# A transformer block on Trainium2: the next batch's layer norm spread over the attention pipeline, tile by tile, and a GpSimd pivot step put ahead of its second half

## The chip, the cores and the metric

One core of one Trainium2 chip. The metric is the time of one execution on the device in microseconds (us); of the kernel before three runs are shown, median 2677.41 us.

## What is computed

For 8 batches of 512 tokens and 576 channels, all in fp32 (the names are the reference's):

```python
ada = silu(c) @ W_ada + b_ada                       # six vectors of 576 per batch
h = layernorm(x) * (1 + scale_msa) + shift_msa
qkv = h @ W_qkv + b_qkv                             # 16 heads of 36
x = x + gate_msa * (softmax(q k.T * 36**-0.5) @ v @ W_proj + b_proj)
h = layernorm(x) * (1 + scale_mlp) + shift_mlp
x = x + gate_mlp * (gelu(h @ W_fc1 + b_fc1) @ W_fc2 + b_fc2)
U, _ = qr(P)                                        # P is 576 x 64
R = expm(skew(silu(cond) @ W.T + b))                # one 64 x 64 rotation per batch
x = x + ((x @ U) @ R - x @ U) @ U.T
```

## The kernel before

The program has three parts: one that loads and splits the weights, the attention stage (all 8 batches), and the MLP stage with the rotation. Operands are split in two parts, high and remainder (`_his` on ScalarE, `_los` on VectorE), and each product is made from the parts; so every result of TensorE is read by both engines.

The attention stage is a pipeline of slots written out by hand. A batch has 64 slots, four for each head. In slot n each engine does its share for a fixed list of things, in the order of its own function `slot`; the engines are tied by semaphores alone, so a slot is no common moment. TensorE in slot n multiplies the scores for the row maximum of slot n + 10, those for the exponentials of slot n + 2, then the unit of work planned for the slot, then the two value products of slot n (lines 1052 and 1053, `values`), which wait for VectorE's remainder `plo` of slot n. VectorE in slot n takes the row maximum of slot n + 9 (line 868), `plo` of slot n (line 875), reads an output if n % 4 is 2 (lines 883 and 886), and then serves the units that TensorE ended in earlier slots.

`FIRST_SLOT` (line 83) is the plan of units: `v` and `qk` tiles of the projections (two slots, or one), `tr` and `p` (transposition and projection of the previous batch's output), `ln` 0 to 4 in slots 41 to 45, `el` (a pivot row of a 64 x 64 elimination, broadcast by a matmul, line 1003) and `rv`. All units take turns in two PSUM banks; a unit waits in `g_free` until the last reader of the unit two before it is done. The elimination, part of the QR, is a chain over all batches with 16 pivots in each: TensorE broadcasts the row of pivot h in `BROADCAST_SLOT`, VectorE copies it a slot later (`take_row`, line 856), GpSimd does the step (`cholesky_step`, lines 582 to 593, or from batch 4 on `sign_step`, lines 620 to 635) in slot 4h + 3, and the next broadcast waits for it.

The layer norm of the next batch goes through the tile buffer `xln` (4 tiles of 128 tokens). `load_x` (line 242, GpSimd's queue, slot 32) brings all four tiles with one DMA; before it `load_next_x` waits for the stores of all four tiles of the batch before (`x1_out`), since `add_x` (lines 673 and 675) keeps the residual sum in the same buffer. `statistics` (lines 249 and 252, VectorE) measures tile n - 36 in slots 36 to 39. `invert` (lines 258 and 260, GpSimd, slot 39) computes the four inverse deviations at once; in GpSimd's slot it stands ahead of the pivot step. `normalise` (line 265, VectorE) takes two tiles each in slots 40 and 41. `transpose_x` (line 940, TensorE) transposes one of five column tiles in each of slots 41 to 45; `modulate` (line 813, VectorE, in the bank) follows one slot later, ScalarE's copy `hT_his` (lines 706 to 709) and VectorE's remainder `hT_los` (line 821) two slots later. The last lines of VectorE's `slot`:

```python
for u in units(b, ENDS_AT.get(n - DVE_LAG - 1, [])):
    if u[0] == "ln":
        hT_los(b, u[1])
if STAT_SLOT <= n < STAT_SLOT + TT and has_next(b):
    statistics(dve, b + 1, n - STAT_SLOT)
```

The last batch has no next input, so none of this stands in it.

## Time and profile before

| what | value |
|---|---|
| runs | 2680.6, 2677.41, 2676.99 us |
| profiled execution, its time | 2683.11 us |
| its span, on the page | 2681.5 us |
| TensorE, VectorE, ScalarE, GpSimd busy | 2365.1, 1428.6, 1098.9, 766.5 us |
| weights and preparation | to about 81 us |
| attention stage | about 81 to 1470 us |
| mean granted TensorE clock | 0.944 |

Busy times are sums over an engine's instructions in one profiled execution; engines work side by side, so they don't add up to the span. An idle time is told with the instruction that ended it. In the rows PE is TensorE, DVE VectorE, ACT ScalarE, POOL GpSimd; PEclk is the granted clock of TensorE as a share of 2.4 GHz.

### The profile page before, as it was taken

How to read it: one execution, taken by the hardware profiler on the slowest of the kernel's cores; microseconds unless marked ns; L12 is line 12 of the kernel's file. 1: busy time of each engine (PE TensorE's matmuls, PEld its weight loads, DVE VectorE, ACT ScalarE, POOL GpSimd, SP SyncE). 2: the span in 40 equal slices, each digit the busy share in tenths (PEclk: the TensorE clock that was granted, in tenths of full speed). 3: DMA queues.
4: the chain of work that ended last, by engine and by line, in shares of the span. 5: the costliest groups of instructions: out<-in, count | busy, mean ns of one | idle time of the engine just before them, and what ended most of it. 6: DMA issues, size and time to landing. Idle time of an engine off the chain costs nothing. (4 is left out here: it accounts for less than half of the span.)

```text
span 2681.5 us, 49135 instructions
## 1 busy us (share of the span) xinstructions
PE 2365.1 (88%) x15081; PEld 2036.1 (76%) x15081; DVE 1428.6 (53%) x2994; ACT 1098.9 (41%) x2362; POOL 766.5 (29%) x1547
## 2 busy tenths in 40 slices
PE   6698988988889789898997468999999999999998
PEld 1466756756667577576774457999999999999998
DVE  3577676676776767767776473333333333333332
ACT  2265555555555555555655122222222222222221
POOL 1033333343434344334445481111111111111110
PEclk9798999989999899899998688999999999999998
DMA  7122222231322222222221241010101010110100
GB/s 227 38 75 72 56 81 70 64 91 51 88 68 59 72 73 85 70 55 80 72 71 54 70 129 40 28 39 28 39 27 39 28 39 31 35 37 30 36 26 27
DMA packets 99893, 160.53 MB, mean 60 GB/s; under 512 B 23296, under 2 KB 43872, under 8 KB 99616
## 3 DMA queue, kind: packets, MB, share of 16 engines
q1 hardware_dynamic: 86752, 110.35, 14.4%
q0 software_dynamic: 11856, 46.60, 5.3%
q8 instruction: 143, 2.34, 0.4%
q14 instruction: 118, 0.97, 0.1%
q10 hardware_dynamic: 1024, 0.26, 0.0%
HBM read 80.10 MB, written 20.16 MB: 37 GB/s over the span
## 5 line engine op out<-in xcount | busy, mean ns | idle before, releaser
L1653 PE MATMUL bank<-h2T,w 128*128 128x256 f32 x4032 | 531.0, 283 | 9.7 <-issue 6.9
L1653 PEld LDWEIGHTS bank<-h2T,w 128*128 128x128 f32 x4032 | 508.0, 191 | 11.3 <-issue 8.1
L1562 DVE TENSOR_TENSOR glo<-bank,ghi 128x256 fp32r<-128x256 f32 x288 | 122.2, 424 | 688.5 <-ACT bank L1529 688.5
L1666 PE MATMUL bank<-w,ghi 128*128 128x288 f32 x2304 | 476.5, 298 | 0.4
L1528 ACT ACTIVATE ghi<-bank,b 128x256 fp32r<-128x256 f32 x288 | 136.4, 474 | 689.4 <-PE bank L1653 689.4
L875 DVE TENSOR_TENSOR plo<-pf,phi 128x512 fp32r<-128x512 f32 x512 | 365.3, 713 | 89.0 <-ACT pf L744 86.1
L868 DVE TENSOR_REDUCE negm<-bank 128x1 f32<-128x512 f32 x512 | 349.3, 683 | 108.9 <-PE bank L1025 103.6
L1666 PEld LDWEIGHTS bank<-w,ghi 128*128 128x128 f32 x2304 | 367.2, 189 | 2.4 <-DVE x2T L1572 2.0
L741 ACT ACTIVATE phi<-bank 128x512 fp32r<-128x512 f32 x512 | 307.6, 601 | 94.5 <-PE bank L1041 58.8
L1666 PE MATMUL bank<-w,glo 128*128 128x288 f32 x1152 | 340.8, 296 | 0.0
L744 ACT ACTIVATE pf<-bank 128x512 f32<-128x512 f32 x512 | 310.0, 605 | 0.2 <-DVE plo L875 0.2
L960 PE MATMUL bank<-hT,wqk 128*128 128x512 f32 x1008 | 261.5, 399 | 2.9 <-DVE hT L821 2.9
L1052 PE MATMUL bank<-phi,vv 128*73 128x512 f32 x512 | 227.2, 444 | 36.2 <-DVE plo L875 35.4
L1025 PE MATMUL bank<-ks,qs 108*128 108x512 f32 x512 | 235.4, 460 | 18.0 <-issue 11.8
L1041 PE MATMUL bank<-qs,ks 109*128 109x512 f32 x512 | 218.7, 427 | 19.3 <-ACT pf L744 13.0
L960 PEld LDWEIGHTS bank<-hT,wqk 128*128 128x128 f32 x1008 | 192.1, 191 | 47.6 <-DVE hT L821 3.3
L1666 PEld LDWEIGHTS bank<-w,glo 128*128 128x128 f32 x1152 | 216.4, 188 | 0.0
L1053 PE MATMUL bank<-plo,vv 128*73 128x512 f32 x512 | 211.3, 413 | 0.0
L948 PEld LDWEIGHTS bank<-wv,hT 128*128 128x128 f32 x896 | 135.4, 198 | 35.4 <-DVE qklo L833 19.9
L948 PE MATMUL bank<-wv,hT 128*128 128x288 f32 x896 | 147.8, 309 | 11.1 <-DVE qklo L833 10.3
L1502 POOL TENSOR_TENSOR xs<-xs,x2T 128x288 f32<-128x288 f32 x64 | 49.5, 807 | 360.5 <-DVE x2T L1572 360.5
L1025 PEld LDWEIGHTS bank<-ks,qs 108*128 108x128 f32 x512 | 102.2, 200 | 64.7 <-issue 27.0
(222 smaller groups left out, 3300.4 us busy)
## 6 DMA issues: line engine op xcount, KB each, us to landing
xln<-x POOLq DMA_DIRECT2D x16, 1152.0 KB, 6.7
qs<-qkhi SPq DMA_DIRECT2D x192, 72.0 KB
ks<-qkhi SPq DMA_DIRECT2D x192, 72.0 KB
wst<-w_fc POOLq DMA_DIRECT2D x34, 288.0 KB, 3.1
x_d<-xln POOLq DMA_DIRECT2D x32, 288.0 KB, 2.5
xa<-x_d SPq DMA_DIRECT2D x32, 288.0 KB, 2.7
xs<-x_d SPq DMA_DIRECT2D x16, 576.0 KB, 4.0
out<-xs SPq DMA_DIRECT2D x16, 576.0 KB, 2.9
```

Source lines behind the costliest of these rows:

```text
L741: act.activation(phi[PBUF[n]][:, :], S[n % 2][:, :], ACT.Exp, scale=SCALE).then_inc(exp_hi, 1)
L744: act.activation(pf[n % 2][:, :], S[n % 2][:, :], ACT.Exp, scale=SCALE).then_inc(exp_f, 1)
L868: dve.tensor_reduce(negm[m // TT % 2][:, m % TT:m % TT + 1], M[m % 2][:, :], AX.X, ALU.max, negate=True).then_inc(m_read, 1)
L875: dve.tensor_tensor(plo[PBUF[n]][:, :], pf[n % 2][:, :], f32(phi[PBUF[n]][:, :]), ALU.subtract).then_inc(p_lo, 1)
L948: mm = pe.matmul(G[g_bank(it, u)][:, 0:HALF], hT[0:rows, a, tt * PAR:(tt + 1) * PAR], wv[0:rows, w, half * HALF:(half + 1) * HALF], start= ...
L960: mm = pe.matmul(G[g_bank(it, u)][:, :], wqk[0:rows, w, t * PAR:(t + 1) * PAR], hT[0:rows, a, :], start=first, stop=last)
L1025: pe.matmul(M[m % 2][:, :], qs[h % RING][0:STACK, qt * PAR:(qt + 1) * PAR], ks[h % RING][0:STACK, :], start=True, stop=True).then_inc(m_fu ...
L1041: pe.matmul(S[m % 2][:, :], ks[h % RING][:, kt * PAR:(kt + 1) * PAR], qs[h % RING][:, :], start=True, stop=True).then_inc(s_full, 1)
L1052: pe.matmul(O[0:2 * HD + 1, :], v, phi[PBUF[n]][:, :], start=(kt == 0), stop=False)
L1053: pe.matmul(O[0:2 * HD + 1, :], v, plo[PBUF[n]][:, :], start=False, stop=(kt == TT - 1)).then_inc(pv, 1)
L1653: mm = pe.matmul(F[ft % 2][:, 0:CH], w1[0:rows, w, ft * PAR:(ft + 1) * PAR], h[0:rows, a, :], start=(i == 0), stop=(i == len(FULL_PASSES) ...
L1666: mm = pe.matmul(Y[2 * tt + half][:, 0:HALF], g[ft % 2][:, span], w2[:, ft, w, half * HALF:(half + 1) * HALF], start=(ft == 0 and i == 0), ...
```

## The change

- `load_x` takes a tile and issues a DMA for it alone; there are a semaphore `x_in` and one `x1_out` per tile, so the load of a tile waits for that tile's store only. The four loads stand in GpSimd's slots 16, 23, 27 and 33.
- Statistics of the four tiles in slots 20, 27, 31 and 36; inverse deviations in two parts, tiles 0 to 2 in slot 33 and tile 3 in slot 37; normalising in slots 34, 35, 37 and 39.
- In GpSimd's slot the pivot step now stands ahead of `invert` and the loads, and step 9 moves from slot 39 to 38. (`invert` itself leaves slot 39.)
- `modulate` moves into the slot of its transposition, `hT_his` and `hT_los` to the slot after it.
- The broadcast of row 0 moves from slot 1 to 2, that of row 11 from slot 47 to 46.

```diff
--- before.py
+++ after.py
@@ -86,18 +86,21 @@
               (43, ("ln", 2)), (44, ("ln", 3)), (45, ("ln", 4)), (48, ("qk", 0)), (50, ("v", 0, 0)), (52, ("qk", 1)),
               (54, ("v", 0, 1)), (57, ("v", 0, 2)), (59, ("qk", 2)), (61, ("v", 0, 3)), (10, ("rv", 0)), (18, ("rv", 1)), (30, ("rv", 2)), (56, ("rv", 3))]
 RV = 4
-BROADCAST_SLOT = {h: TT * h + 1 for h in range(HEADS)} | {10: 40, 11: 47}
+BROADCAST_SLOT = {h: TT * h + 1 for h in range(HEADS)} | {0: 2, 10: 40, 11: 46}
 FIRST_SLOT = sorted(FIRST_SLOT + [(_n, ("el", _h)) for _h, _n in BROADCAST_SLOT.items()], key=lambda at: (at[0], at[1][0] != "el"))
 IN_ONE_SLOT = [("v", 1, 2), ("v", 1, 3), ("p", 0, 1), ("p", 1, 0), ("p", 2, 0), ("p", 2, 1)]
 TR_SLOT = [_n for _n, _u in FIRST_SLOT if _u[0] == "tr"]
 assert all(_n % TT == TT - 1 for _n in TR_SLOT)
 MAX_LEAD = 10
-STAT_SLOT, INVERT_SLOT, NORM_SLOT = 36, 39, 40
-LOAD_SLOT, RESIDUAL_SLOT = 32, 48
+LOAD_AT = {16: 0, 23: 1, 27: 2, 33: 3}
+STAT_AT = {20: 0, 27: 1, 31: 2, 36: 3}
+INVERT_AT = {33: (0, 3), 37: (3, 4)}
+LN_NORM_AT = {34: 0, 35: 1, 37: 2, 39: 3}
+RESIDUAL_SLOT = 48
 EARLY = 5
 EARLY_SLOT = 28
 ACT_LAG, DVE_LAG = 1, 1
-ELIM_SLOT = {TT * _h: _h for _h in range(HEADS)}
+STEP_SLOT = {(38 if _h == 9 else TT * _h + 3): _h for _h in range(HEADS)}
 
 
 def shift(unit):
@@ -213,7 +216,8 @@
         mv = sb(attn, "mv", [PAR, TT, 2])
         rstd = sb(attn, "rstd", [PAR, 2, TT])
         mhalf = sb(attn, "mhalf", [PAR, TT])
-        x_in, st_done, mv_done = sem("x_in"), sem("st_done"), sem("mv_done")
+        x_in = [sem(f"x_in{i}") for i in range(TT)]
+        st_done, mv_done = sem("st_done"), sem("mv_done")
         rstd_step, ln_norm = sem("rstd_step"), sem("ln_norm")
         stages = ExitStack()
         cond = sb(stages, "cond", [PAR, KT + 1, BATCH])
@@ -237,31 +241,32 @@
 
         xb = x.rearrange("b (t p) c -> b p t c", p=PAR)
 
-        def load_x(engine, b):
-
-            engine.dma_start(xln[:, :, :].unsqueeze(1), xb[bass.ds(b, 1)].rearrange("o p t c -> p o t c")).then_inc(x_in, 16)
+        def load_x(engine, b, tt):
+
+            engine.dma_start(xln[:, tt, :].unsqueeze(1), xb[bass.ds(b, 1), :, tt, :].rearrange("o p c -> p o c")).then_inc(x_in[tt], 16)
 
         def statistics(dve, b, tt):
 
-            if tt == 0:
-                dve.wait_ge(x_in, 16 * (b + 1))
+            dve.wait_ge(x_in[tt], 16 * (b + 1))
             for half in range(2):
                 dve.bn_stats(stats[:, tt, half, :], xln[:, tt, half * HALF:(half + 1) * HALF]).then_inc(st_done, 1)
             dve.wait_ge(st_done, (b * TT + tt + 1) * 2)
             alone(dve)
             dve.bn_aggr(mv[:, tt, :], stats[:, tt, :, :]).then_inc(mv_done, 1)
 
-        def invert(pool, b):
-
-            pool.wait_ge(mv_done, TT * (b + 1))
+        def invert(pool, b, part):
+
+            first, end = part
+            done = 4 * b + (2 if first else 0)
+            pool.wait_ge(mv_done, TT * b + end)
             alone(pool)
-            pool.tensor_scalar(rstd[:, 0, :], mv[:, :, 1], LN_EPS, None, ALU.add).then_inc(rstd_step, 1)
-            pool.wait_ge(rstd_step, 2 * b + 1)
-            pool.tensor_tensor(rstd[:, 1, :], rstd[:, 0, :], mhalf[:, :], ALU.pow).then_inc(rstd_step, 1)
+            pool.tensor_scalar(rstd[:, 0, first:end], mv[:, first:end, 1], LN_EPS, None, ALU.add).then_inc(rstd_step, 1)
+            pool.wait_ge(rstd_step, done + 1)
+            pool.tensor_tensor(rstd[:, 1, first:end], rstd[:, 0, first:end], mhalf[:, first:end], ALU.pow).then_inc(rstd_step, 1)
 
         def normalise(dve, b, tt):
 
-            dve.wait_ge(rstd_step, 2 * b + 2)
+            dve.wait_ge(rstd_step, 4 * b + (4 if tt == TT - 1 else 2))
             dve.tensor_scalar(xln[:, tt, :], xln[:, tt, :], mv[:, tt, 0:1], rstd[:, 1, tt:tt + 1],
                               ALU.subtract, ALU.mult).then_inc(ln_norm, 1)
 
@@ -287,7 +292,8 @@
 
             @block.gpsimd
             def _(pool):
-                load_x(pool, 0)
+                for tt in range(TT):
+                    load_x(pool, 0, tt)
                 pool.memset(ident[:, :], 0.0).then_inc(const_ready, 1)
                 pool.memset(below[:, :], 0.0).then_inc(const_ready, 1)
                 pool.memset(dcol[:, :], 0.0).then_inc(const_ready, 1)
@@ -308,7 +314,8 @@
                     rows = PAR if t < KT else REM
                     pool.dma_start(stage[i % 3][0:rows, 0:n], src[t * PAR:t * PAR + rows, :]).then_inc(stage_in[i % 3], 16)
                     if i == 2:
-                        invert(pool, 0)
+                        for part in INVERT_AT.values():
+                            invert(pool, 0, part)
 
             @block.scalar
             def _(act):
@@ -463,7 +470,8 @@
         early_moved = sem("early_moved")
         ax_full, ax_free = sem("ax_full"), sem("ax_free")
         a_hi = sem("a_hi")
-        gate_in, r_in, xo_done, x1_out = sem("gate_in"), sem("r_in"), sem("xo_done"), sem("x1_out")
+        gate_in, r_in, xo_done = sem("gate_in"), sem("r_in"), sem("xo_done")
+        x1_out = [sem(f"x1_out{i}") for i in range(TT)]
         fixed = sem("fixed")
         elim, picked, row_ready = sem("elim"), sem("picked"), sem("row_ready")
         wrot_in = sem("wrot_in")
@@ -636,17 +644,18 @@
                     pool.wait_ge(elim, base + 9)
                     pool.sem_inc(row_ready, 1)
 
-                def load_next_x(b):
+                def load_next_x(b, tt):
                     if not isinstance(b, int) or b >= 2:
-                        pool.wait_ge(x1_out, 16 * TT * (b - 1))
-                    load_x(pool, b)
+                        pool.wait_ge(x1_out[tt], 16 * (b - 1))
+                    load_x(pool, b, tt)
 
                 def load_residual(b):
 
                     if not isinstance(b, int) or b < BATCH - 1:
                         pool.wait_ge(g_full, g_use(b, ("ln", KT)) + 1)
                     if isinstance(b, int) and b == BATCH - 1:
-                        pool.wait_ge(x1_out, 16 * TT * b)
+                        for tt in range(TT):
+                            pool.wait_ge(x1_out[tt], 16 * b)
                     pool.dma_start(xln[:, :, :].unsqueeze(1), xb[bass.ds(b, 1)].rearrange("o p t c -> p o t c")).then_inc(r_in, 16)
                     if not isinstance(b, int) or b >= 1:
                         pool.wait_ge(g_free, g_use(b, ("p", TT - 1, 1)) + 3)
@@ -672,7 +681,7 @@
                     pool.wait_ge(g_free, g_use(it, ("p", qt, 1)) + 3)
                     pool.tensor_tensor(xln[:, qt, :], xln[:, qt, :], xo[qt % 2][:, :], ALU.add).then_inc(xo_done, 1)
                     pool.wait_ge(xo_done, b * TT + qt + 3)
-                    pool.dma_start(x1b[bass.ds(b, 1), :, qt, :].rearrange("o p c -> p o c"), xln[:, qt, :].unsqueeze(1)).then_inc(x1_out, 16)
+                    pool.dma_start(x1b[bass.ds(b, 1), :, qt, :].rearrange("o p c -> p o c"), xln[:, qt, :].unsqueeze(1)).then_inc(x1_out[qt], 16)
 
                 def slot(b, n, phase):
                     if n % TT == 3 and is_there(b, n - TT):
@@ -680,19 +689,20 @@
                     for _, qt, half in [u for u in units(b, ENDS_AT.get(n - 2, [])) if u[0] == "p"]:
                         if half == 1:
                             add_x(b - 1, b, qt)
-                    if n == LOAD_SLOT and has_next(b):
-                        load_next_x(b + 1)
-                    if n == INVERT_SLOT and has_next(b):
-                        invert(pool, b + 1)
+                    if n == 0 and is_there(b, 0):
+                        pick_rows(b, phase)
+                    if n in STEP_SLOT and is_there(b, 0):
+                        (sign_step if phase else cholesky_step)(b, STEP_SLOT[n])
+                    if n in INVERT_AT and has_next(b):
+                        invert(pool, b + 1, INVERT_AT[n])
+                    if n in LOAD_AT and has_next(b):
+                        load_next_x(b + 1, LOAD_AT[n])
                     if n == RESIDUAL_SLOT and is_there(b, 0):
                         load_residual(b)
-                    if n == 0 and is_there(b, 0):
-                        pick_rows(b, phase)
-                    if n - 3 in ELIM_SLOT and is_there(b, 0):
-                        (sign_step if phase else cholesky_step)(b, ELIM_SLOT[n - 3])
 
                 run_phases(pool, slot, turn_to_signs)
-                pool.wait_ge(x1_out, 16 * TT * BATCH)
+                for tt in range(TT):
+                    pool.wait_ge(x1_out[tt], 16 * BATCH)
 
             @block.scalar
             def _(act):
@@ -780,10 +790,9 @@
                         move_mrow(b, (n + 4) // TT)
                     if n == EARLY_SLOT and is_there(b, 0):
                         move_early(b)
-                    for u in units(b, ENDS_AT.get(n - ACT_LAG - 1, [])):
+                    for u in units(b, ENDS_AT.get(n - ACT_LAG, [])):
                         if u[0] == "ln":
                             hT_his(b, u[1])
-                    for u in units(b, ENDS_AT.get(n - ACT_LAG, [])):
                         if u[0] == "v":
                             v_his(b, u[1], u[2])
                         if u[0] == "qk":
@@ -892,9 +901,12 @@
                         p_los(b, n)
                     if n % TT == 2 and is_there(b, n - TT):
                         read_o(b, n)
+                    for u in units(b, ENDS_AT[n]):
+                        if u[0] == "ln":
+                            modulate(b, u[1])
                     for u in units(b, ENDS_AT.get(n - DVE_LAG, [])):
                         if u[0] == "ln":
-                            modulate(b, u[1])
+                            hT_los(b, u[1])
                         if u[0] == "v":
                             v_los(b, u[1], u[2])
                         if u[0] == "qk":
@@ -907,14 +919,10 @@
                             take_row(b, u[1], phase)
                         if u[0] == "rv":
                             take_rotation(b, u[1])
-                    for u in units(b, ENDS_AT.get(n - DVE_LAG - 1, [])):
-                        if u[0] == "ln":
-                            hT_los(b, u[1])
-                    if STAT_SLOT <= n < STAT_SLOT + TT and has_next(b):
-                        statistics(dve, b + 1, n - STAT_SLOT)
-                    if NORM_SLOT <= n < NORM_SLOT + TT // 2 and has_next(b):
-                        normalise(dve, b + 1, 2 * (n - NORM_SLOT))
-                        normalise(dve, b + 1, 2 * (n - NORM_SLOT) + 1)
+                    if n in STAT_AT and has_next(b):
+                        statistics(dve, b + 1, STAT_AT[n])
+                    if n in LN_NORM_AT and has_next(b):
+                        normalise(dve, b + 1, LN_NORM_AT[n])
 
                 run_phases(dve, slot)
```

## Rows read from the trace of the kernel before

**Rows 1.** The page: busy time of each engine in the whole span

```profile
PE 2365.1 (88%) x15081; PEld 2036.1 (76%) x15081; DVE 1428.6 (53%) x2994; ACT 1098.9 (41%) x2362; POOL 766.5 (29%) x1547
```

**Rows 2.** Busy time by stretch; columns as in the first line; last, seven stretches v33 to v48

```profile
core 0: us, PE busy (x) PEld busy (x) DVE busy (x) ACT busy (x) POOL busy (x), PEclk, DMA share, GB/s
455.50:544.45 88.95, 84.64 (x476) 67.86 (x475) 60.85 (x116) 48.99 (x102) 33.98 (x73) 0.98 0.21 61
544.45:587.30 42.85, 30.43 (x124) 20.56 (x123) 36.16 (x72) 24.06 (x48) 12.62 (x29) 0.80 0.28 77
587.30:632.30 45.00, 38.41 (x201) 30.13 (x200) 27.57 (x52) 23.48 (x48) 17.61 (x42) 0.93 0.28 82
...
sum 299.30, PE 209.41 PEld 139.99 DVE 249.80 ACT 166.07 POOL 91.73; mean PE 29.92 PEld 20.00 DVE 35.69 ACT 23.72 POOL 13.10
```

**Rows 3.** Who waited for whom, whole span: us in total, times, longest

```profile
DVE negm L868 <- PE bank L1025: 103.6, 149, 4.3
...
PE bank L1052 <- DVE plo L875: 35.4, 49, 2.3
...
PE bank L940 <- DVE hT L821: 27.9, 17, 1.8
...
PE bank L1003 <- POOLq L637: 25.9, 9, 5.7
...
PE bank L1003 <- POOLq L595: 20.0, 5, 5.2
```

**Rows 4.** VectorE's timeline, slots 36 to 40 of batch 2: start us, us, engine, line, operation

```profile
550.01 0.82 DVE L249 BATCH_NORM_STATS2 stats<-xln 128x6 f32<-128x288 f32 x2 [0.90 <-DMA xln<-x]
...
551.06 0.67 DVE L868 TENSOR_REDUCE negm<-bank 128x1 f32<-128x512 f32 x1
...
555.71 0.27 DVE L856 COPY prow<-bank 64x128 f32<-64x128 f32 x1
...
560.88 1.07 DVE L265 TENSOR_SCALAR xln<-xln,mv,rstd 128x576 f32<-128x576 f32 x2 [0.35 <-POOL rstd L260]
```

**Rows 5.** GpSimd's timeline, slots 39 and 40 of batch 2

```profile
560.83 0.67 POOL L582 TENSOR_TENSOR small<-prow,small 64x1 f32<-64x1 f32 x1
...
563.87 0.44 POOL L593 TENSOR_TENSOR chol<-chol,carry 64x127 f32<-64x127 f32 x1
```

**Rows 6.** TensorE's timeline, slots 39 to 44 of batch 2

```profile
558.33 0.70 PE L1052 MATMUL bank<-phi,vv 128*73 128x512 f32 x1 [2.25 <-DVE plo L875]
...
564.61 0.77 PE L1003 MATMUL bank<-chol,pick 128*128 128x128 f32 x2 [4.30 <-POOLq L595]
...
575.92 1.09 PE L940 MATMUL bank<-ident,xln 128*128 128x128 f32 x4 [1.82 <-DVE hT L821]
```

**Rows 7.** All engines' timeline, slots 20 and 21 of batch 2

```profile
508.19 1.42 POOL L673 TENSOR_TENSOR xln<-xln,xo 128x576 f32<-128x576 f32 x1 [0.26 <-POOL chol L593]
...
508.78 1.39 DVE L875 TENSOR_TENSOR plo<-pf,phi 128x512 fp32r<-128x512 f32 x1 [0.56 <-ACT pf L744]
...
513.03 1.18 PE L993 MATMUL bank<-wp,aT 128*128 128x288 f32 x7 [0.34 <-DVE vv L827]
```

**Rows 8.** Groups by line, whole span: busy us, mean ns of one, idle before

```profile
L813 DVE TENSOR_SCALAR bank<-bank,adaT 128x512 f32<-128x512 f32 (+1 forms) x40 | 32.5, 812 | 5.8 <-PE bank L940 5.7
...
L821 DVE TENSOR_TENSOR hT<-bank,hT 128x512 fp32r<-128x512 f32 (+1 forms) x40 | 27.3, 682 | 9.1 <-ACT hT L706 6.6 <-ACT hT L709 2.4
...
L242 POOL DMA_DIRECT2D xln<-x x8 | 7.1, 883 | 7.0 <-POOL chol L593 3.4 <-POOL chol L635 2.7 <-POOLq L1786 0.8
```

**Rows 9.** DMA issues: line, engine, operation, number, KB each, median us to landing

```profile
xln<-x POOLq DMA_DIRECT2D x16, 1152.0 KB, 6.7
...
x_d<-xln POOLq DMA_DIRECT2D x32, 288.0 KB, 2.5
xa<-x_d SPq DMA_DIRECT2D x32, 288.0 KB, 2.7
...
gate<-ada_d POOLq DMA_DIRECT2D x8, 288.0 KB, 7.1
```

## The prediction

> **What bounds the kernel now.** I read the page first: TensorE is busy for 88% of the span, VectorE for 53%, GpSimd for 29% [rows 1]. That is a mean over two stages, and the change touches the attention stage alone, so the second view is the engines' busy time by stretch. Batch 2 takes from 455.5 to 632.3 us. Up to slot 33, TensorE is busy 84.6 of 88.95 us at a granted clock of 0.98; from the second value product of slot 33 to that of slot 48 (I call these moments v33 and v48) it is busy only 30.4 of 42.85 us at 0.80, and here VectorE, with 36.2 us, is the fullest engine [rows 2]. Here lies the layer norm of the next batch. Batches 0 to 6 have such a stretch each, 299.3 us in all; batch 7 has no next input. The third view, who waited for whom, names three waits of TensorE that belong to it: the broadcast of a pivot row for GpSimd (25.9 + 20.0 us), the value product for VectorE's remainder of the probabilities (35.4 us), the transposition of the normalised input for VectorE's `hT` remainder (27.9 us) [rows 3].
>
> The timelines of batch 2 show how one leads to the next. In slot 36 VectorE stands 0.90 us until the whole input has landed, then measures one tile in each of slots 36 to 39, 1.05 us each from the first statistics to the next row maximum [rows 4]. GpSimd sits until the fourth tile is measured, computes the inverse deviations, and only then starts pivot step 9, 560.83 to 564.31 [rows 5], although its row was copied out at 555.71 [rows 4]. TensorE is 2.25 us late at slot 39's value product and waits 4.30 us more at the broadcast of pivot 10 in slot 40; in slot 44 a transposition waits 1.82 us for a remainder that VectorE takes two slots after the tile's own transposition [rows 6].
>
> **The change, part by part**, in batch 2's times.
>
> 1. Statistics. Tiles 0 to 2 leave the stretch: 3 x 1.05 = 3.15 us of VectorE. In slots 27 and 31 they fall on time in which VectorE waits for TensorE's scores (103.6 us for row maxima over the kernel [rows 3]); I put them at nothing, and without that cover at 1.05 us each. In slot 20 the tile isn't free: `v_los` of the last value tile follows in slot 21, and the projection's matmul already waits 0.34 us for it [rows 7]. The statistics move it by 1.05 us, which TensorE loses in batches 1 to 6; in batch 0 no projection follows, and slot 27 has less cover: I take 1.0. Sum: 7.3 us lost.
>
> 2. Loads. GpSimd issues four loads instead of one: three more at no more than the 0.88 us of the one now [rows 8], 2.7 us per batch in gaps of an engine that is 29% busy [rows 1]: nothing on the path. Each first waits for one tile's store, issued two or three slots before; stores land in 2.5 us [rows 9]. How long a quarter load takes the trace doesn't show; its bounds are the 2.5 us of that 288 KB store and the 6.7 us of the whole load. I take 2.7, the 288 KB read of the second stage, the nearest row [rows 9]. The tightest is tile 3, issued at about 543.6 (0.5 us after the whole load now, behind the first inverse) and needed at about 550.0 in slot 36. At 2.7 VectorE's wait of 0.90 us vanishes; at 6.7 some 0.3 stays.
>
> The Trainium skill speaks against such a split (SBUF — State Buffer, "The DMA setup-cost knee"): every DMA pays some 2 us that don't shrink with its bytes. By its formula, an estimate, four quarters take 10.7 us together where the whole takes 4.7, and one takes 2.7; since each tile is waited for by itself, the sum would be the same.
>
> 3. Normalising and the pivot step. Tiles 0 and 1 are now normalised in slots 34 and 35, 0.53 us each (1.07 for two [rows 4]), where TensorE follows VectorE closely: its value product of slot 35 comes 0.5 us later, and slot 36's is held by the first half of `qk` tile 8 anyway. Statistics of tile 3 end where those of tile 0 did, for want of the 0.90 us of waiting; a normalisation replaces a block of statistics in slot 37. The pivot row is copied after `qk_los(8)`, which waits for TensorE and ScalarE, so at 555.7 as before. But step 9 starts at once: the copy's 0.27 us and the 0.30 us in which an engine here answers another (564.31 to 564.61), so 556.3 and not 560.83. It takes its 3.48 us, to 559.8, and the broadcast follows at 560.1 instead of 564.61: 4.5 us earlier. TensorE comes there at about 558.2 (VectorE, without two blocks of statistics, starts slot 39's remainder at 556.5; value product and scores follow), so some 1.9 us of its wait are left. What is late next is the step itself, behind `qk_los(8)`.
>
> 4. Modulation, up to v48. Normalising leaves slots 40 and 41 (2 x 1.05 us). The transposition of slot 41 starts 1.3 us after the broadcast, at 561.4, `modulate(0)` 0.9 us later at 562.3, and ends at 563.0. From there VectorE's own list sets the pace: 0.6 us each for row maximum, remainder of the probabilities and `hT_los`, 0.72 for `modulate` (means of 0.68 and 0.81 less the 0.09 by which two records overlap [rows 8]), 0.6 for reading an output in slots 42 and 46. Slot 42's remainder starts at 563.7, those of 43 to 47 at 566.8, 569.3, 571.8, 574.3, 576.7. The value product follows 1.03 us later, 577.7, and slot 48 costs TensorE its own 2.6 us: v48 at 580.4, not 587.3. From broadcast to v48 that is 20.3 us, not 22.7. The waits of 1.8 us before transpositions go, since `hT_los` comes a slot earlier. What is late next: `modulate`, now in the transposition's own slot, may wait for it at the lower clock, 0 to 0.3 us for each of four tiles; I take off 0.45 us per batch.
>
> The stretch gains 4.5 + 2.4 = 6.9 us in batch 2. The same working in the others (the seven differ only in what slots 37 to 47 waited) gives 6.0 to 7.5 us each and takes their 299.3 us to about 252.6, so 46.7 us; less 3.1 for the modulation's wait and 7.3 for part 1, 36.3.
>
> 5. Broadcasts. Row 11's, in slot 46 instead of 47, starts step 11 a slot earlier. Of the 45.9 us that broadcasts wait for GpSimd [rows 3] slot 40 has 38.7; the other 7.2, in slots 49 and 57 and mostly in batches 3 to 7, bound this gain; I take 4.4. Row 0's, in slot 2, is copied in slot 3 in a gap of VectorE, and step 0 still ends over 1 us ahead of slot 5's broadcast: nothing.
>
> 6. Before the loop three more load issues, 2.7 us of GpSimd, come ahead of the weight loads: 0 to 2.7 us lost, I take 0.7, since the ada weights are loaded on another queue beside them.
>
> Sum: 36.3 + 4.4 - 0.7 = 40.0 us off the profiled execution's 2683.1 us (span 2681.5). The median of the runs, 2677.4, stands 0.2% below it, and I take the same 40 off that: 2637.
>
> **Bounds.** The stretch can't be shorter than VectorE's work in it: 36.2 - 3.15 = 33.0 us against 42.85, 9.8 us per batch. With 1.05 lost in slot 20 and 4 from part 5 that is 65 us, 2612. From below: only the earlier step pays, 4.5 x 7 - 7.3 = 24 us, 2653; with tiles landing at 6.7 us and 2 us lost before the loop 2657.
>
> **The rivals.** (a) *The step alone pays*, 2653: after slot 40 the ring of transposition, modulation, copy and remainder, and not VectorE's list, sets the 2.5 to 3.1 us per slot. For it: 1.82 us of waiting in that ring [rows 6]. Against: VectorE is busy 36.2 of 42.85 us [rows 2], and the wait is for work that now comes a slot sooner.
>
> (b) *GpSimd and VectorE get in each other's way*: step 9 and the first load issues now run beside normalisations. The trace shows such a meeting: the remainder of slot 20 takes 1.39 us, where the mean of `hT_los`, an operation of the same size, is 0.68 [rows 8], while GpSimd adds the residual for 1.42 us [rows 7]. At two such meetings of 0.7 us more per batch, 10 us: 2647. The Trainium skill has the rule (SBUF — State Buffer, "Who interferes with whom"): the two engines share one port pair, and the later one is held for the whole instruction of the earlier. By that rule rows 7 are no accident, and the trace agrees.
>
> (c) *Slower: tile loads come late.* A tile's statistics stand in VectorE's list ahead of the next remainder, and TensorE's value product waits for that; there are now four such places per batch, not one. For tile 3 it decides from a landing of 6.4 us on; each us beyond costs one in each of seven batches. At 14 us, 2637 + 7 x 7.6 = 2690. For it: a 288 KB load of GpSimd's, the gate's, takes 7.1 us [rows 9]. Against: the DMA engines are busy 0.28 of the time here [rows 2].
>
> (d) *No change*: the kernel has another limit just behind, and each us saved returns as a wait in slots 49 to 63. Against: TensorE is busy 38.4 of 45 us there at a clock of 0.93 [rows 2], so its own list sets the pace.
>
> **The numbers.** The forecast, 2637, 0.64; more than it, towards 2612, 0.08; (a) 0.10; (b) 0.09; (c) 0.05; (d) 0.04. The range 2617 to 2658 takes in (a), (b) and most of what lies beyond the forecast. A measurement of this kernel can tell about 0.2%, 5 us, from no change; only (c) and (d) lie within it or above, so faster 0.91, same 0.04, slower 0.05.
>
> **What would show it.** Right: the two rows of the broadcast's wait for GpSimd fall from 45.9 to about 16 us; the value product of slot 39 waits under 1 us; no transposition waits 1.8 us; the stretch takes about 36 us at a clock near 0.9; step 9 starts within 0.7 us of its row's copy; the projection's wait for `vv` in slot 21 grows to 1.4 us. Wrong: VectorE waiting for `xln` in slots 20, 27, 31 or 36 (c), step 9 over 4 us in batch 2 (b), slots 43 to 46 at 3 us each (a), longer slots 49 to 63 (d).

## The result and the profile after

Over 11 runs each, the changed kernel takes 2671.3 us (2666.5 to 2677.0) and the kernel before 2681.7 (2677.0 to 2691.8): a ratio of 0.9955, 95% interval 0.9941 to 0.997. The change gains 10 us by the medians and 12 by the ratio, where 40 were forecast; the range began at 2617 and ended at 2658. The profiled execution took 2667.94 us, 15.2 less than that of the kernel before.

From here on, vn is the moment at which the second value product of slot n starts, and gap n the time from vn to v(n+1).

The page of the kernel after, and its busy time by stretch (v33 to v48 of batch 2, then v39 to v48, then the sum of the seven v33 to v48; [rows 1, 2] are the same of before):

```profile
span 2666.4 us, 49217 instructions
...
PE 2366.0 (89%) x15081; PEld 2030.2 (76%) x15081; DVE 1423.1 (53%) x2994; ACT 1100.6 (41%) x2362; POOL 801.5 (30%) x1587
```
```profile
540.90:581.20 40.30, 30.37 (x124) 19.45 (x123) 33.00 (x63) 24.22 (x48) 17.30 (x35) 0.87 0.21 60
...
554.00:581.20 27.20, 19.66 (x78) 12.51 (x77) 20.56 (x37) 15.82 (x31) 9.67 (x23) 0.81 0.14 37
...
sum 283.70, PE 215.87 PEld 138.16 DVE 228.29 ACT 168.29 POOL 124.41; mean PE 30.84 PEld 19.74 DVE 32.61 ACT 24.04 POOL 17.77
```

The stretch fell from 299.3 to 283.7 us, not to 255.7 (252.6 and the 3.1 for the modulation's wait). 21.5 us of VectorE's work have left it (249.8 to 228.3), but the clock is only 0.87 in batch 2, and 0.81 once TensorE has come to slot 39. GpSimd is busy for 32.7 us more: almost one more step falls into the stretch (in batch 2 four, where there were three and the start of a fourth), and its instructions have become longer.

The waits of TensorE in the kernel after: us in total, times, longest.

```profile
PE bank L1060 <- DVE plo L884: 47.7, 79, 1.1
PE bank L956 <- DVE qklo L842: 14.9, 28, 0.8
PE bank L1011 <- POOLq L645: 14.5, 6, 3.3
...
PE bank L1011 <- POOLq L603: 11.5, 4, 2.9
...
PE bank L948 <- DVE hT L830: 10.7, 17, 1.7
```

Against [rows 3] the broadcast's wait for GpSimd went from 45.9 to 26.0 us (16 forecast), the transposition's from 27.9 to 10.7; the value product's wait for the remainder rose from 35.4 to 47.7, in more and shorter pieces.

Where the time went, gap by gap, in us. The first two columns are before and after; the others belong to the experiments below (mean of batches 1 to 6; the last line sums v33 to v48 over batches 0 to 6):

| gap | before | after | step alone | modul. back | filler | placed | placed, new modul. | the same + filler |
|---|---|---|---|---|---|---|---|---|
| 20 | 3.92 | 4.84 | 3.90 | 4.84 | 4.84 | 3.91 | 3.90 | 3.90 |
| 34 | 1.94 | 2.49 | 1.94 | 2.47 | 2.43 | 1.94 | 1.94 | 1.94 |
| 35 | 2.56 | 3.00 | 2.57 | 2.77 | 2.82 | 2.57 | 2.57 | 2.57 |
| 38 | 3.74 | 2.22 | 3.73 | 2.22 | 2.23 | 2.61 | 2.61 | 2.62 |
| 39 | 7.23 | 4.86 | 2.39 | 4.87 | 4.26 | 4.11 | 3.97 | 3.55 |
| 40 | 3.09 | 3.07 | 4.63 | 3.07 | 1.67 | 3.11 | 2.82 | 1.67 |
| 41 | 1.73 | 2.55 | 2.45 | 1.96 | 2.63 | 1.92 | 2.52 | 2.62 |
| 42 | 3.14 | 3.07 | 3.40 | 3.15 | 3.10 | 3.07 | 3.10 | 3.10 |
| 43 | 3.79 | 2.57 | 3.63 | 3.59 | 2.58 | 3.68 | 2.58 | 2.58 |
| 45 | 1.04 | 2.55 | 1.27 | 1.06 | 2.51 | 0.95 | 2.51 | 2.54 |
| 47 | 2.98 | 3.71 | 3.33 | 3.16 | 3.36 | 2.91 | 3.81 | 3.01 |
| 49 | 2.15 | 2.80 | 2.20 | 2.24 | 2.77 | 2.24 | 2.78 | 2.74 |
| sum | 299.4 | 283.7 | 282.4 | 275.0 | 266.8 | 264.8 | 274.6 | 258.6 |

Slots 38 and 39 give back 3.9 us a batch; gaps 20, 34, 35, 47 and 49 take 3.3 of it.

The critical place in the kernel after, batch 2. The batch stands 3.54 us earlier in this trace than in that of before (v33 at 540.90 and 544.45), so 3.54 is to be added before times are compared. TensorE first, then GpSimd, then VectorE:

```profile
557.74 0.77 PE L1011 MATMUL bank<-chol,pick 128*128 128x128 f32 x2 [2.86 <-POOLq L603]
558.16 0.77 PE L1060 MATMUL bank<-phi,vv 128*73 128x512 f32 x1
...
560.59 1.05 PE L948 MATMUL bank<-ident,xln 128*128 128x128 f32 x4
```
```profile
552.70 0.54 POOL L590 TENSOR_TENSOR small<-prow,small 64x1 f32<-64x1 f32 x1 [3.01 <-DVE prow L865]
553.22 0.99 POOL L591 TENSOR_TENSOR small<-prow,pick 64x1 f32<-64x1 f32 x1
554.40 1.02 POOL L594 TENSOR_SCALAR small<-chol,small,lower 64x1 f32<-64x1 f32 x1 [0.18 <-POOL small L591]
...
556.60 0.81 POOL L601 TENSOR_TENSOR chol<-chol,carry 64x127 f32<-64x127 f32 x1
```
```profile
552.21 0.27 DVE L865 COPY prow<-bank 64x128 f32<-64x128 f32 x1
...
553.60 0.57 DVE L270 TENSOR_SCALAR xln<-xln,mv,rstd 128x576 f32<-128x576 f32 x1
...
554.69 0.67 DVE L884 TENSOR_TENSOR plo<-pf,phi 128x512 fp32r<-128x512 f32 x1
...
561.83 0.82 DVE L822 TENSOR_SCALAR bank<-bank,adaT 128x512 f32<-128x512 f32 x1 [4.73 <-PE bank L948]
```

Three things are to be seen here. The step starts 0.2 us after its row is copied, as it should, but takes 4.71 us and not 3.48, and its long instructions end where one of VectorE's ends: L591 at 554.21, the normalisation at 554.17; L594 at 555.42, the remainder at 555.36. After its wait of 2.86 us TensorE runs at the low clock (a transposition of four tiles takes 1.05 us, in a fast stretch 0.60), and needs 2.85 us from the broadcast to the first transposition. And VectorE stands for 4.73 us at `modulate(0)`, with the row maximum and the remainder of slot 42 queued behind it.

The loads cost nothing. Their row, and no row of VectorE waiting for `xln`:

```profile
xln<-x POOLq DMA_DIRECT2D x32, 288.0 KB, 3.3
```

### The profile page after: what moved, and what is told of

Its sections match the earlier page's. It is cut to its first block and busy times, and to the rows that moved or that the text cites. A ratio compares the mean times of both kernels' runs of the same rounds, so it can differ in the third digit from the quotient of the medians.

```text
span 2666.4 us, 49217 instructions
## 1 busy us (share of the span) xinstructions
PE 2366.0 (89%) x15081; PEld 2030.2 (76%) x15081; DVE 1423.1 (53%) x2994; ACT 1100.6 (41%) x2362; POOL 801.5 (30%) x1587
## 5 line engine op out<-in xcount | busy, mean ns | idle before, releaser
L1060 PE MATMUL bank<-phi,vv 128*73 128x512 f32 x512 | 223.9, 437 | 48.5 <-DVE plo L884 47.7
L1001 PE MATMUL bank<-wp,aT 128*128 128x288 f32 x832 | 131.1, 303 | 24.8 <-DVE qklo L842 10.7
```

The lines of the kernel that those rows point to most:

```text
L1060: pe.matmul(O[0:2 * HD + 1, :], v, phi[PBUF[n]][:, :], start=(kt == 0), stop=False)
```

## The experiments

Fifteen kernels, run in four groups; medians, and ratios to runs of the kernel before on the same chip with 95% intervals. "Filler" is dead work: products of a weight tile into the bank that the broadcast then overwrites, issued by TensorE before it waits for GpSimd. No result changes by it.

**The order alone.** Before, with one edit:

```diff
+                    if n - 3 in ELIM_SLOT and is_there(b, 0):
+                        (sign_step if phase else cholesky_step)(b, ELIM_SLOT[n - 3])
                     if n == LOAD_SLOT and has_next(b):
...
-                    if n - 3 in ELIM_SLOT and is_there(b, 0):
-                        (sign_step if phase else cholesky_step)(b, ELIM_SLOT[n - 3])
```

> The kernel before with one thing moved: in GpSimd's slot 39 the pivot step stands ahead of the inverse deviations. Theory A (most of what the change gains is the step's earlier start; the rest of the change gives and takes about evenly): the wait of TensorE at slot 40's broadcast falls from 4.3 to 5.7 us to 1 to 3 us, the inverse deviations come a step later, so normalising and slot 41's transposition may wait; 5 to 15 us faster than before. Rival B (the step needs the room that the moved statistics make): the gain of the step comes back as a wait for the normalised tiles in slots 40 and 41, within 4 us of before.

2667.55 us, 0.9947 [0.993, 0.9964]: two lines give the whole gain of the change. The broadcast no longer waits, but then TensorE waits for the tiles, and the clock falls all the same:

```profile
551.43 0.46 PE L1003 MATMUL bank<-chol,pick 128*128 128x128 f32 x2 [0.24 <-POOLq L595]
...
554.47 0.63 PE L940 MATMUL bank<-ident,xln 128*128 128x128 f32 x2
556.15 0.96 PE L940 MATMUL bank<-ident,xln 128*128 128x128 f32 x2 [1.06 <-DVE xln L265]
```

Gap 39 fell by 4.8 us, gap 40 rose by 1.5. So everything else in the change together gained nothing; the rest of the study asks which parts eat up what the others bring.

**Modulation and broadcasts.** After, with the old places of the modulation and of row 11's broadcast (first; the edit is shown), and of the two broadcasts alone, rows 0 and 11 (second):

```diff
-BROADCAST_SLOT = ... | {0: 2, 10: 40, 11: 46}
+BROADCAST_SLOT = ... | {0: 2, 10: 40, 11: 47}
-                    for u in units(b, ENDS_AT[n]):
-                        if u[0] == "ln":
-                            modulate(b, u[1])
                     for u in units(b, ENDS_AT.get(n - DVE_LAG, [])):
                         if u[0] == "ln":
-                            hT_los(b, u[1])
+                            modulate(b, u[1])
...
+                    for u in units(b, ENDS_AT.get(n - DVE_LAG - 1, [])):
+                        if u[0] == "ln":
+                            hT_los(b, u[1])
```

> The changed kernel with modulation, copy and remainder of the layer norm back in their old slots, and row 11's broadcast in slot 47 again. Theory A (after slot 40 VectorE's list and the low clock set the pace, and the modulation's place only moves waits): within 4 us of the changed kernel. Rival B (the moved modulation pays, as the prediction had it): the waits of 1.8 us before transpositions are back, 8 to 17 us slower than the changed kernel.

> The changed kernel with the two broadcasts alone back in slots 1 and 47. Theory A (e2's 7 us came from the modulation): within 3 us of the changed kernel. Rival (they came from the broadcasts): 5 to 9 us faster than it.

2663.3 us, 0.9927 [0.9914, 0.994], with the modulation back: faster than the change by 8 us, which neither expectation had. 2669.86, 0.995 [0.9933, 0.9966], with the broadcasts alone back: no difference from the change that the times can show. So the new place of the modulation costs about 7 us here. What the broadcasts' new place brings is within the noise of the times, but the traces have it: in the last batch the wait of 3.18 us at slot 49's broadcast goes, and v48 to v63 takes 24.4 us in the changed kernel against 28.3 in the kernel before and 29.0 with the broadcasts back.

**Statistics.** After, with the first tile measured a slot later, behind `v_los`:

```diff
-STAT_AT = {20: 0, 27: 1, 31: 2, 36: 3}
+STAT_AT = {21: 0, 27: 1, 31: 2, 36: 3}
```

> The changed kernel with the first tile's statistics in slot 21, behind the value tile's remainder, instead of slot 20. Both traces show slot 20 to 21 longer by 0.84 to 0.98 us in batches 1 to 6. Theory A (the statistics hold up only v_los): 4 to 6 us faster than the changed kernel. Rival (they cost the same wherever they stand, since VectorE is full there): within 1.5 us of it.

2668.22 us, 0.9947 [0.9928, 0.9965]. Gap 20 falls back from 4.84 to 3.90 in every batch, but the whole falls by 3 us only, within the scatter of both and less than the 4 to 6 expected; gap 35 was 3.3 us long here, as TensorE ran more often at the low clock there.

**The clock after the wait.** After, with filler:

```diff
+                    if h == 10:
+                        for _ in range(10):
+                            pe.matmul(G[g_bank(it, u)][:, :], wqk[:, 0, 0:PAR], wqk[:, 1, 0:512], start=True, stop=True)
```

> The changed kernel with ten products of 128 x 512 that nobody reads, issued by TensorE ahead of its wait for pivot 10 (slot 40), some 2.3 us of its wait of 2.9 to 3.3 us; they are added work, and their result is overwritten. Theory A (the low granted clock after that wait costs the time between broadcast and transposition, 2.85 us where the same instructions need about 1.3 at full clock): the first transposition starts 1.3 to 1.6 us after the broadcast, the clock of the stretch rises, 7 to 14 us faster than the changed kernel. Rival B (the clock falls for another reason or costs nothing on the path): same time or slower, by up to 2 us, and the transposition still 2.8 us behind the broadcast.

2645.68 us, 0.986 [0.9842, 0.9877]: 25 us off the change, where 7 to 14 were expected, by work that is thrown away; 16.9 us of it lie in the stretch. TensorE's timeline, and the busy time from v39 to v48, whose row in the kernel after has 27.20 us at 0.81:

```profile
546.19 2.43 PE L1010 MATMUL bank<-wqk 128*128 128x512 f32 x10
549.04 0.46 PE L1014 MATMUL bank<-chol,pick 128*128 128x128 f32 x2 [0.42 <-issue]
...
550.58 0.60 PE L948 MATMUL bank<-ident,xln 128*128 128x128 f32 x4
```
```profile
545.50:569.50 24.00, 18.47 (x89) 11.67 (x88) 19.78 (x36) 15.05 (x30) 9.11 (x22) 1.00 0.16 42
```

From v39 to the broadcast it takes 3.54 us, little less than in the changed kernel (3.72), but the first transposition follows 1.5 us after it instead of 2.6 to 2.9, in every batch, and batch 2 runs at a clock of 1.00 up to v48. The order of the work is the same in both kernels. So the wait costs its own length and then about 1.3 us once more in the low clock behind it; the other 1 us a batch is saved in gaps 39 and 47.

Another 7.5 us of the 25 lie outside the stretch. Gap 63, the end of the loop over batches, is 9.20 and 9.94 us long in batches 1 and 2 of the changed kernel and 6.05 and 6.16 here. There TensorE waits for nothing that the profile shows, twice in the changed kernel and once in this one (first the changed kernel, then this one):

```profile
620.88 0.76 PE L1033 MATMUL bank<-ks,qs 108*128 108x512 f32 x1 [3.52 <-issue]
...
624.41 0.58 PE L1049 MATMUL bank<-qs,ks 109*128 109x512 f32 x1 [2.77 <-issue]
```
```profile
608.36 0.50 PE L1036 MATMUL bank<-ks,qs 108*128 108x512 f32 x1 [2.77 <-issue]
```

This is not one execution's chance: in batches 1 and 2 gap 63 is 8.6 to 9.9 us long in all eleven kernels without filler, the one before among them, and 5.9 to 7.0 in all six with it, be it 6, 8, 10 or 16 products. Whether the length of TensorE's program does it wasn't tried.

The Trainium skill (TensorE: Matmul & The Clock Gate, Part 1) has two levels for this clock, 1.2 and 2.4 GHz; the durations of 1.05 and 0.60 us for the same transposition agree with it. Its remark that the ramp costs under 1% of a typical kernel is of the right size for this one wait: 16.9 of 2671 us is 0.6%. What all the low stretches cost together no run shows.

The same on the kernel before, with 16 products for its longer wait:

> The kernel before with sixteen such products ahead of the wait for pivot 10 and nothing else changed, some 3.7 us of its wait of 4.3 to 5.7 us. Theory A (the clock): broadcast to transposition falls from 2.85 to about 1.4 us, the clock of the stretch rises from 0.80, 10 to 20 us faster than before with added work and no wait removed. Rival B (the clock falls already with the 2.25 us of slot 39's wait, ahead of the filler): under 5 us.

2690.84 us, 1.0035 [1.0024, 1.0047]: slower. The attention stage did get shorter (1343.0 to 1331.4 us from first to last value product), but it began 5.0 us later (the other kernels spread over 5.9 us in this), and the MLP stage, whose code the edit doesn't touch, took 20.3 us longer. TensorE's waits in it, of this kernel and then of before:

```profile
PE bank L1656 <- issue: 17.4, 10, 2.2
```
```profile
PE bank L1653 <- issue: 6.9, 5, 1.6
```

These are 10 us of it, waits for nothing that the profile shows. In none of the other kernels with filler did the MLP stage take over 3.2 us more than in the kernel before. What makes it longer here wasn't tried. The run is inconclusive on the whole time, and bears out the clock's part only in place: gap 40 fell from 3.1 to 1.7 us in the mean, as expected, but gap 42, behind it, rose by 1.1 us, and the stretches gave 5.3 us in all. Gap 63 gave 4.5 of the rest.

**Where the normalisations stand.** After, with all four in slot 40, as before:

```diff
-LN_NORM_AT = {34: 0, 35: 1, 37: 2, 39: 3}
+LN_NORM_AT = {40: (0, 1, 2, 3)}
```

> The changed kernel with all four tiles normalised in VectorE's slot 40, where it waits 4.7 us anyway, instead of in slots 34, 35, 37 and 39. Theory A (in slots 34 and 35 a normalisation delays TensorE by 0.5 us and at times drops its clock; beside pivot steps 8 and 9 it stretches them to 4.4 and 4.7 us from 3.3 and 3.5): slots 34 and 35 are back at 1.94 and 2.56 us, step 9 takes under 4.2 us, TensorE's wait at slot 40 is shorter; 5 to 12 us faster than the changed kernel. Rival B (the steps are stretched by VectorE's row maxima and remainders packed more densely, not by the normalisations): step 9 stays over 4.5 us, only slots 34 and 35 gain, 3 to 7 us.

2673.74 us, 0.9962 [0.9944, 0.998]. Gaps 34 and 35 go back to 1.94 and 2.57, but the step becomes longer still, 6.5 us (5.5 to 6.0 in the sign step's batches), and the broadcast waits 3.7 to 4.7. Neither expectation had that. GpSimd, then VectorE:

```profile
555.88 0.54 POOL L590 TENSOR_TENSOR small<-prow,small 64x1 f32<-64x1 f32 x1 [3.97 <-DVE prow L865]
...
557.08 2.98 POOL L594 TENSOR_SCALAR small<-chol,small,lower 64x1 f32<-64x1 f32 x1 [0.18 <-POOL small L591]
...
560.38 1.35 POOL L598 TENSOR_SCALAR carry<-prow,small 64x127 f32<-64x127 f32 x1 [0.17 <-POOL dcol L595]
```
```profile
557.97 2.04 DVE L270 TENSOR_SCALAR xln<-xln,mv,rstd 128x576 f32<-128x576 f32 x4
```

An instruction that writes 64 numbers took 2.98 us and ended at 560.06, 0.05 us after the four normalisations. In the kernel with the order alone, where VectorE normalises after the step, the same instruction takes 0.33 us beside a row maximum, and the step 3.2:

```profile
548.82 0.33 POOL L586 TENSOR_SCALAR small<-chol,small,lower 64x1 f32<-64x1 f32 x1 [0.18 <-POOL small L583]
...
550.68 0.46 POOL L593 TENSOR_TENSOR chol<-chol,carry 64x127 f32<-64x127 f32 x1
```

This is rival (b), and here it is shown by moving VectorE's work alone. The Trainium skill's rule (SBUF — State Buffer, "Who interferes with whom"), that the later engine is held for the whole of the earlier one's instruction, agrees in that GpSimd stands until VectorE is done. The trace adds that four in a row hold it through all four, and that by the records the held instruction had started first: at 557.08, VectorE's remainder at 557.37 and the normalisations at 557.97.

Then the other way: the last tile is normalised in slot 38, ahead of `qk_los` and of the row's copy, so that no normalisation meets the step.

```diff
-LN_NORM_AT = {34: 0, 35: 1, 37: 2, 39: 3}
+LN_NORM_AT = {34: 0, 35: 1, 37: 2}
+                    if n == 38 and has_next(b):
+                        normalise(dve, b + 1, 3)
                     for u in units(b, ENDS_AT[n]):
```

> The changed kernel with one normalisation moved: tile 3 in VectorE's slot 38, ahead of the copy of pivot row 9, instead of in slot 39, where it runs beside pivot step 9. Four normalisations beside the step (all in slot 40) made it 6.5 us long, one in slot 39 4.7 us, none 3.2 us. Theory A (VectorE's normalisation and GpSimd's step hold each other up): step 9 takes 3.2 to 3.6 us (3.7 to 4.0 with signs), TensorE's wait at slot 40 falls from 2.9 to 3.3 us to 1.2 to 2.0 us, 6 to 12 us faster than the changed kernel. Rival B (the step is stretched by remainders and row maxima that stand close together in VectorE's list): step 9 stays over 4.3 us and the time within 3 us of the changed kernel.

2661.11 us, 0.9925 [0.991, 0.994]. The step takes 3.85 us (4.53 in the batches of the sign step, after 4.71 and 5.10), the broadcast waits 2.0 and 2.7 us: 8 to 10 us off the change (by ratios and by medians), for moving one instruction of 0.57 us. The step was expected at 3.2 to 3.6; what is left over 3.2 lies mostly in the instruction of line 594, which still takes 1.02 us and ends 0.05 us after a remainder of VectorE's.

**Together.** The modulation and broadcasts back, the normalisations in slot 40, the first statistics in slot 21; the same with 8 products of filler; and the change with modulation and broadcasts back and 10 products:

> The changed kernel with three placements altered: modulation and its followers in their old slots (with row 11's broadcast in slot 47 and row 0's in slot 1), first statistics in slot 21, normalising in slot 40. If the losses found so far are separate, they add up to 8 for the modulation, 5 for slot 20 and 5 to 10 for the normalising: ratio to the kernel before 0.986 to 0.990. If they share one cause (each us saved comes back as a wait for the pivot step in slot 40), it stays at 0.991 or more.

> The same three placements and, ahead of the wait for pivot 10, eight products of 128 x 512 that nobody reads (some 1.9 us of TensorE). Theory A (the clock's fall after that wait is a cost of its own): 10 to 20 us faster than without them, ratio 0.977 to 0.984. Rival B (with a shorter wait the clock no longer falls): no gain from them, or a loss of up to 5 us.

> The changed kernel with modulation in its old slots (row 11's broadcast in 47, row 0's in 1) and ten such products ahead of the wait for pivot 10. The old place of the modulation was worth 7 us without them, the products 25 us in the changed kernel. If both hold side by side, ratio 0.981 to 0.984. If the old place's gain lay in work that VectorE did during the wait at the low clock, it shrinks with the wait: 0.985 to 0.987.

2662.9 us, 0.9935 [0.992, 0.9951]; 2654.23, 0.9892 [0.9877, 0.9908]; 2651.34, 0.9888 [0.9872, 0.9903]. The first undoes all that had been seen to cost and is no better than the modulation back alone, since the step at 6.5 us takes it all. In the second 2.6 us of waiting are left behind the filler, and the clock still falls in batches 1 to 3, where the first transposition follows 2.85 us after the broadcast. The third was expected at 0.987 at most.

**Placed by what was learnt.** The change with modulation and broadcasts in their old places, the first statistics in slot 21, and the normalisations away from slots 34 and 35 and from the step; the same with 6 products of filler; then both again with the modulation and broadcasts in their new places. The edit that all four share:

```diff
-STAT_AT = {20: 0, 27: 1, 31: 2, 36: 3}
+STAT_AT = {21: 0, 27: 1, 31: 2, 36: 3}
-LN_NORM_AT = {34: 0, 35: 1, 37: 2, 39: 3}
+LN_NORM_AT = {36: (0,), 37: (1, 2)}
+                    if n == 38 and has_next(b):
+                        normalise(dve, b + 1, 3)
```

> The changed kernel with every piece put where it costs least by the traces: first statistics in slot 21; normalising in slots 36, 37, 37 and 38 (ahead of the copy of row 9), so away from slots 34 and 35 and from step 9; modulation and its followers in their old slots. If the losses are separate: slot 20 back at 3.9 us, 34 and 35 at 1.94 and 2.56, step 9 at 3.2 to 3.6 us, ratio to the kernel before 0.982 to 0.987. If what is saved ahead of slot 40 only makes TensorE wait there at the low clock, 0.989 or more.

> The same with six products of 128 x 512 that nobody reads ahead of the wait for pivot 10, 1.4 us of TensorE. Theory A (the clock costs something of its own as long as TensorE waits over 1 us there): broadcast to transposition 1.5 us, 8 to 14 us faster than without them, ratio 0.974 to 0.981. Rival B: with a wait under 2 us the clock stays high without them, no gain.

> Statistics and normalising placed as in e15, modulation and broadcasts as in the changed kernel, no filler. Theory A (the new place costs because VectorE stands in front of it while TensorE waits for the pivot; that wait is 2.0 to 2.7 us here, not 2.9 to 3.3): 2 to 7 us slower than e15, ratio 0.990 to 0.992. Rival B (the new place is as good once the step isn't stretched): within 2 us of e15.

> The same with six products of 128 x 512 that nobody reads ahead of the wait for pivot 10. In e14, with the old place, TensorE stood for the remainders in slots 43 and 44 and the clock fell there: 3.99 and 4.12 us for slots 43 and 44 where e4, with the new place, took 3.10 and 2.58. Theory A (with the wait filled the new place is the better one): 4 to 9 us faster than e14, ratio 0.981 to 0.984. Rival B (both places need VectorE's 2.5 us per slot): within 2 us of e14.

| modulation and broadcasts | without filler | with 6 products |
|---|---|---|
| old places | 2651.07, 0.9888 [0.9871, 0.9904] | 2643.17, 0.9849 [0.9832, 0.9866] |
| new places | 2661.34, 0.992 [0.9903, 0.9937] | 2635.81, 0.9825 [0.9807, 0.9843] |

The last is the fastest of the study, 47 us under the kernel before (the stretch at 258.6 us, and 5 us less at the loop's end than without filler). The small table has the point: the new places lose 10 us without filler and gain 7 with it (the changed kernel: they lose 8 without, and gain 6 with 10 products). The kernels with new places ran on another chip than those with old ones; by the ratios it is 9 and 6 us, and the second is at the edge of what the intervals can tell. The traces part the two: with filler the stretches are 3.5 us shorter (262.1 to 258.6), which is the modulation's, and v48 to v63 of the last batch 3.2 (28.1 to 24.9), which is that of row 11's broadcast. Without filler the stretches are 9.9 longer. In the modulation's old place the transpositions wait for the remainder two slots behind, and the clock falls there. The kernel with old places and filler, TensorE, slots 43 and 44 of batch 2:

```profile
555.60 0.63 PE L952 MATMUL bank<-ident,xln 128*128 128x128 f32 x4 [2.20 <-DVE hT L831]
...
559.22 1.09 PE L952 MATMUL bank<-ident,xln 128*128 128x128 f32 x4 [1.44 <-DVE hT L831]
...
559.96 0.78 PE L1067 MATMUL bank<-phi,vv 128*73 128x512 f32 x1
```

Gaps 42 and 43 are 3.99 and 4.12 us long in that kernel, and 3.10 and 2.58 with the new places. The price of the new place is VectorE's stand at `modulate(0)`, which lasts as long as TensorE needs from its wait to the end of the first transposition: 4.73 us in the changed kernel, 1.90 in the fastest one, in batch 2 each.

## Why the prediction was wrong

The forecast was one mechanism with a sum, and the mechanism's places were right while its prices weren't. In batch 2, in the times of before (after + 3.54):

| step of the prediction | forecast | measured |
|---|---|---|
| 1: gap 20 grows | 1.05 | 0.89 |
| 2: a quarter load lands in | 2.7 | 3.3, no wait for it |
| 3: step 9 starts | 556.3 | 556.24 |
| 3: step 9 takes | 3.48 | 4.71 |
| 3: broadcast of pivot 10 | 560.1 | 561.28 |
| 4: broadcast to transposition | 1.3 | 2.85 |
| 4: transposition to `modulate(0)` | 0.9 | 1.24 |
| 4: remainder of slot 42 | 563.7 | 566.90 |
| 4: remainder of slot 42 to that of 47 | 13.0 | 13.01 |
| 4: v47 to v48 | 2.6 | 3.65 |
| v48 | 580.4 | 584.79 |

**The largest miss is in part 4.** "The transposition of slot 41 starts 1.3 us after the broadcast" was a duration at the full clock, put behind a wait of about 2 us. The trace of before has this very place after its 4.30 us of waiting [rows 6]: 564.61 to 567.46, 2.85 us, with the broadcast's pair at 0.77 us, where it takes 0.46 at the full clock. The transposition there, in the kernel before:

```profile
567.46 0.90 PE L940 MATMUL bank<-ident,xln 128*128 128x128 f32 x4
```

The prediction left a wait of 1.9 us and put the clock's fall behind it at nothing, without a reason. The filler run shows that the 1.3 us between 2.85 and 1.54 are the clock's; the other 0.25 of the 1.55 are the forecast's. Gap 47, which the prediction called slot 48's own 2.6 us, took 3.65 (its value product and scores at 0.63 us each after a wait of 0.95). Both together are 2.6 of the 4.4 us missing in batch 2.

**The second is in part 3.** The step's length, 3.48 us, was taken from a trace in which VectorE had little left to do beside it: two normalisations during its first operations, one remainder, and then nothing. VectorE in the kernel before:

```profile
562.47 0.68 DVE L875 TENSOR_TENSOR plo<-pf,phi 128x512 fp32r<-128x512 f32 x1
565.41 0.28 DVE L856 COPY prow<-bank 64x128 f32<-64x128 f32 x1 [2.26 <-PE bank L1003]
```

Moved ahead, the step meets a normalisation and three remainders between 553.00 and 557.10, and the normalisation and the second remainder hold two of its short instructions to their ends. I had priced this as rival (b) at 0.7 us in two places of each batch and given it 0.09. The mechanism was right; it cost 1.2 us a batch (in the sign step's batches 5.10 against 3.91), and it isn't an alternative to the forecast but a term of its sum. Moving one normalisation gives 0.86 of it back.

**The modulation's new place** was priced as 0 to 0.3 us for each of four tiles. The tiles after the first do keep to that. The first doesn't: it holds VectorE for 4.73 us, with the row maximum and remainder of slot 42 behind it, and so passes the whole lateness of TensorE on to slot 42. I had listed this wait as what is "late next" and not asked who is queued behind it.

**Part 3, slots 34 and 35.** Gap 34 grew by the 0.55 us forecast. Gap 35 wasn't to grow; it did by 0.44 in the mean, nearly all from batches 1 and 3 (1.26 and 1.41 us), where the clock is low after a wait of 1.15 us. Why the other batches escape with the same order of work stays open; in the run with statistics in slot 21 it was other batches.

**Part 5** forecast 4.4 us out of 7.2 of waiting in slots 49 and 57. The traces have 4.0 of it, in the last batch alone (v48 to v63, 28.3 to 24.4 us), where slot 49's broadcast waited 3.18 us; the wait of 1.3 at slot 57 stayed. In batches 0 to 6 slot 49's wait has gone too, but what gap 48 gave (4.8 us in all) gap 49 took back (4.3), as the `v` tile of slot 50 now waits for `qklo` (4.5 us in seven batches, 0.7 before). So the size was right, in part by luck: batches 3 to 6, which the prediction counted in, gave nothing.

**Right were** part 1 for slot 20 (0.84 to 0.98 us in batches 1 to 6, 5.5 in all; the run with slot 21 shows the cause; the 1.0 for batch 0 didn't come), part 2 and the exclusion of rival (c), the step's start, VectorE's pace of 2.6 us a slot from 42 to 47, which excludes rival (a) for those slots, and the stretch of [rows 2] as the place of the change.

In the stretch 28.0 us are missing against the forecast (283.7 against 255.7). Batch 2 has 1.2 (step) + 1.55 (first transposition) + 0.34 (`modulate`) + 1.05 (gap 47), 4.1 us; less the 0.45 already taken off for the modulation 3.7, and seven times that is 26 us. Outside it the profiled executions are 3 us better than forecast: part 1 cost 1.8 us less, gap 30 of batch 0 fell by 2.2, and gap 63 took 1.8 more, with small terms besides. So the failure lies in the stretch.

What stays open: why the clock falls in some batches and not in others after the same short waits; and what moves the waits put down to issue when filler is added, at the loop's end and in the MLP stage.

## What to carry to other kernels

Price the work behind a wait at the clock that the trace shows behind that wait, not at the full one: a wait of TensorE of 3 us cost 3 us and then over 2 more (16.9 us in seven batches). Where such a wait can't be removed, products whose result is overwritten fill it; but time the whole kernel and look at every stage, since such edits also moved waits elsewhere, once for the better and once for the worse.

Keep VectorE's work that reads and writes only SBUF away from a chain of small GpSimd operations on the critical path: the chain of seven took 3.2 us with no normalisation beside it and 6.5 beside four. And before an instruction is put nearer to what it waits for, look at what stands behind it in its engine's list.

## What the runs showed of the hardware that was not expected

- A GpSimd operation on 64 x 1 numbers took 0.33 us beside a row maximum of VectorE's, and 2.98 us beside a remainder and four of its 128 x 576 fp32 normalisations. It ended 0.05 us after the last of the four, though by the records it had begun before all of them.
- A load of 288 KB landed in 3.3 us and one of 1152 KB in 6.0, both medians of the kernel after (6.7 before [rows 9]): four quarters added up come to about twice the whole, and VectorE waited for none of them.
- Waits put down to issue moved when TensorE got 6 to 16 more instructions: gap 63 of batches 1 and 2 was 8.6 to 9.9 us in eleven kernels without them and 5.9 to 7.0 in six with them. Sixteen in the kernel before came with 20.3 us more in the MLP stage, 10 of them as TensorE's issue waits. The cause of either isn't shown.
